# A fused attention and routed feed-forward kernel: new beats for the value pieces and the output chunks in every second unit of the causal stage, and a later beat for one block of weight scaling

## The chip, the cores and the metric

The kernel runs on one core of a Trainium2 chip. Its time is the device time of one execution, in microseconds (us). The engines are PE (TensorE, matmuls and transposes), DVE (VectorE), ACT (ScalarE), POOL (GpSimd) and SP, which here only issues DMAs. Each engine executes its own list of instructions in order and stops at a semaphore wait until another engine has done its part.

## The reference, cut to what matters

```python
x = _layernorm(x + attn(x))      # 8 batches x 1024 tokens x 256 features, 16 heads of 16, causal
x = _layernorm(x + ffn(x))       # windows of 128 tokens with 8 heads, and 256 routed tokens per batch

# attn
xn = (x - mu) / sqrt(var + 1e-6) * ln_g + ln_b
q, k, v = split(xn @ w_qkv.T + b_qkv)
probs = softmax(where(causal, q @ k.T * scale, -inf) / 0.1) * clip(sigmoid(xn @ w_ent.T + b_ent), 0.1, 2.0)
out = ((probs @ v) @ w_out.T + b_out) * 0.1

# ffn (light part): rmsnorm(x, gamma) @ wq, @ wkv; softmax inside each window; @ wo
```

The change lies in `attn`, the causal stage, which takes the first 1393 us of the program.

## The kernel before

**Units and beats.** `causal_attention` computes attention in 16 units. A unit is one batch `b` and one group of 8 heads `hg`; its number is `u = 2 * b + hg`, so an odd unit is a batch's second (`hg == 1`). A step of the program is 96 beats. In a beat `n`, PE makes one block of raw scores for the row maxima (`psS`, L972, always 32 beats or more ahead of the unit's own work) and one block of scores the other way round with the maximum folded in (`psT`, L981, with the mask at L984 on the diagonal). DVE reduces `psS` to a maximum (L751 or L754), and ACT takes the exponential of `psT` into `pf` (L655). Both PSUM tiles have three buffers, so PE may be three beats ahead of either engine. In every eighth beat (6, 14, 22, ..., 62, 70, 78, 86, 94) PE also multiplies two items of probabilities with the values (L953, into `psO`). A program order by hand fixes all of this: every engine runs `for n in range(BEATS)` and looks in tables which further work belongs to a beat.

**The further work on PE.** All of it goes through one PSUM bank, `psM`. A task that writes `psM` first waits until the task before it has been evicted (`task_before`). The kinds are:

- `v0` to `v7` (table `V_SLOT`, odd units only): the values of the next batch, four matmuls in this beat and in the next (L919). DVE adds the bias two beats after the first half: `v0` to `v3` into `vx` (L791), `v4` to `v7` into `vst` (L796, printed as `o_mem`).
- `ot0` to `ot3` (table `OT_SLOT`): four transposes of a finished output chunk (L910). DVE takes the sums' reciprocal one beat later (L726, `orec`) and writes the chunk two beats later (L737, `AO`). `ot3` belongs to the unit before.
- `m0` and `m1` (`M0_SLOT`, `M1_SLOT`): one transpose of the row maxima (L896). DVE copies it one beat later (`mt`, L719), SP stores it to DRAM (L444) and loads it back, spread over `qs` (L447). The maxima of `m0` are needed at beat 0 of the next unit, those of `m1` at beat 48.
- `xt`, `pj`, `at`, `y`: the other projections; their beats in an odd unit (`pj` at 9, 15, 20, 26) are not touched.

In an odd unit before batch 6, DVE has further work too: `bn_stats` for a later batch in beats 62 to 69 (L672), means in 70 to 73 (L679), the normalized input `xn` in 78 to 85 (L688), and the chain for the maxima in 81 to 83.

**The last unit.** In unit 15 (`b = 7, hg = 1`) there are no value pieces and, from beat 32 on, no raw scores. There DVE also prepares the next stage at a fixed beat. `local_inputs.fold` multiplies the weights by gamma (four `tensor_scalar`, L123 and L124) and `local_inputs.scales(v, 0)` makes the scales of the first 512 tokens (L114 to L118). A drain step `(B, 0)` follows, with the projections of the last batch.

```python
                for n in range(BEATS):
                    if (b, hg, n) == (B - 1, 1, 60):
                        local_inputs.fold(v)
                        local_inputs.scales(v, 0)
```

Of the kernel before, what the change touches and what calls it, by code (L numbers as in the profile page):

```python
# [17 lines left out]
B, S, H = 8, 1024, 256  # L18
# [22 lines left out]
def need(eng, sem, value):  # L41

    if isinstance(value, int) and value <= 0:
        return
    eng.wait_ge(sem, value)
# [81 lines left out]
def causal_attention(nc, x, ln_g, ln_b, w_qkvT, b_qkv, w_ent, b_ent, w_outT, b_out, toks_in, stat_dram, part_dram, x1_dram, scol, ident, local_inputs, local_weights):  # L127

    with ExitStack() as ctx:
# [156 lines left out]
        PJ_SLOT = {0: (23, 28, 33, 39), 1: (9, 15, 20, 26)}  # L286
        AT_SLOT = (48, 51, 55, 58)
        Y_SLOT = (66, 71, 76, 81)
        V_SLOT = (40, 44, 49, 55, 65, 71, 76, 81)
        GATE_SLOT, VX0_SLOT, VX1_SLOT = 58, 66, 10  # L290
        OT_SLOT = {0: {45: 3, 61: 0, 89: 1, 92: 2}, 1: {32: 3, 58: 0, 61: 1, 84: 2}}
        M0_SLOT = {0: 87, 1: 87}
        M0_CHAIN, M1_CHAIN = BEATS // 2 + 1 + SHIFT, SHIFT
        CHAIN = {0: (0, 1), 1: (2, 3), 2: (4,)}
        PARTS_OUT = {0: (35, 45), 1: (22, 33)}
# [36 lines left out]
        def tasks(b, hg, mid):  # L332
# [3 lines left out]
            if f["main"]:  # L336
                out[M1_SLOT] = ("m1", 0)
            out.update({s: ("ot", k) for s, k in OT_SLOT[hg].items() if f["tail" if k == 3 else "main"]})
            if f["epi"]:
                out.update({s: ("at", k) for k, s in enumerate(AT_SLOT)})  # L340
                out.update({s: ("y", k) for k, s in enumerate(Y_SLOT)})
            if f["vals"]:
                out.update({s: ("v", k) for k, s in enumerate(V_SLOT)})
            if f["ahead"]:
                out[M0_SLOT[hg]] = ("m0", 0)
            if f["pre"]:
# [38 lines left out]
        def _(sp):  # L385
# [23 lines left out]
            def step(b, hg, mid):  # L409
# [14 lines left out]
                def stacks(half):  # L424

                    if half == 0:
                        need(sp, pt_out, 64 * (u + 3))
                        if mid or u >= 0:
                            need(sp, sc, BEATS * (u + 1))
                    if mid or u >= 0:  # L430
                        need(sp, stc, BEATS * u + BEATS // 2 * (half + 1))
                    hs = slice(4 * half, 4 * half + 4)
                    feats = slice(4 * HD * half, 4 * HD * half + 4 * HD)
                    for s in range(6):
                        rows = slice(HD * s, HD * s + HD)
                        sp.dma_start(qs[hg][rows, hs, :], part_dram[0, Q_SLOT[s], feats, :].rearrange("(h d) t -> d h t", d=HD))\
                          .then_inc(stk[hg][half], 16)
                        sp.dma_start(ks[hg][rows, hs, :], part_dram[1, K_SLOT[s], feats, :].rearrange("(h d) t -> d h t", d=HD))\
                          .then_inc(stk[hg][half], 16)

                def maxima(uu, half):
                    need(sp, m_out, 2 * uu + half + 1)
                    need(sp, m_in, 16 * (2 * uu + half))
                    sp.dma_start(stat_dram[half], mt[:]).then_inc(m_dram, 16)  # L444
                    need(sp, m_dram, 16 * (2 * uu + half + 1))
                    g = hg if half else 1 - hg
                    sp.dma_start(qs[g][QK_ROWS:QK_ROWS + PARTS, 4 * half:4 * half + 4, :],  # L447
                                 stat_dram[half].rearrange("(c h t) k -> c h (t k)", c=PARTS, h=4)).then_inc(m_in, 16)
# [8 lines left out]
                for n in range(BEATS):  # L457
# [14 lines left out]
                    if f["proj"] and n == BEATS // 2:  # L472
                        stacks(0)
                    if f["ahead"] and n == M0_SLOT[hg] + 1:
                        maxima(u + 1, 0)
# [107 lines left out]
        def _(act):  # L583
# [3 lines left out]
            def step(b, hg, mid):  # L587
                f = flags(b, hg, mid)
                u = 2 * b + hg
                for n in range(BEATS):  # L590
# [4 lines left out]
                    if h == 0:  # L595
                        pu, pm = item_back(u, m, AV_LAG + 1)
                        if (f["main"] if m > AV_LAG else f["tail"]) and pm % NCH in CHUNK_ENDS:
# [4 lines left out]
                            act.activation(oT[:, c, :], psO[:], ACT.Copy).then_inc(o_cp, 1)  # L602
                    if f["vals"] and n - 2 in V_SLOT[0:4]:
                        k = V_SLOT.index(n - 2)
                        need(act, v_ps, 8 * (b + 1) + k + 1)
# [54 lines left out]
        def _(v):  # L660
# [30 lines left out]
            def step(b, hg, mid):  # L691
# [24 lines left out]
                def maxima_out(uu, half):  # L716
                    need(v, m_ps, 2 * uu + half + 1)
                    need(v, m_dram, 16 * (2 * uu + half))
                    v.tensor_copy(mt[:], mT).then_inc(m_out, 1)  # L719

                def chunk_sums(k):

                    e = chunk_no(u, k)
                    need(v, ot_ps, e + 1)
                    need(v, o_out, e)
                    v.reciprocal(orec[:], psM[:].rearrange("p (t h c) -> p t h c", t=4, h=4)[:, :, :, HD]).then_inc(o_rec, 1)  # L726

                def chunk_out(k):

                    e = chunk_no(u, k)  # L730
                    uu_hg = hg if k < 3 else 1 - hg
                    qd, c = divmod(k, 2)
                    need(v, o_rec, e + 1)
                    if k == 0 and hg == 0:
                        need(v, at_ps, 4 * b)
                    cols = slice(P * uu_hg + 4 * HD * qd, P * uu_hg + 4 * HD * qd + 4 * HD)
                    v.tensor_tensor(AO[:, 4 * c:4 * c + 4, cols].rearrange("p t (h d) -> p t h d", d=HD),  # L737
                                    psM[:].rearrange("p (t h c) -> p t h c", t=4, h=4)[:, :, :, 0:HD],
                                    orec[:].unsqueeze(3).to_broadcast([P, 4, 4, HD]), ALU.mult).then_inc(o_out, 1)

                for n in range(BEATS):
                    if (b, hg, n) == (B - 1, 1, 60):
                        local_inputs.fold(v)
                        local_inputs.scales(v, 0)
                    if f["ahead" if n >= SHIFT else "main"]:
# [7 lines left out]
                        else:  # L753
                            v.tensor_reduce(m2[:, i, j, c:c + 1], psS[:, ns % 3, 0:w], AX.X, ALU.max).then_inc(mx, 1)  # L754
                    if n - 1 in OT_SLOT[hg] and f["tail" if OT_SLOT[hg][n - 1] == 3 else "main"]:
                        chunk_sums(OT_SLOT[hg][n - 1])
                    if n - 2 in OT_SLOT[hg] and f["tail" if OT_SLOT[hg][n - 2] == 3 else "main"]:
                        chunk_out(OT_SLOT[hg][n - 2])
                    if f["main"] and n - M1_CHAIN in CHAIN:
# [4 lines left out]
                    if f["ahead"] and n - M0_CHAIN in CHAIN:  # L764
                        for stage in CHAIN[n - M0_CHAIN]:
                            maxima(u + 1, 0, stage)
                    if f["ahead"] and n == M0_SLOT[hg] + 1:
                        maxima_out(u + 1, 0)
# [6 lines left out]
                    if not mid and (b, hg, n) == (-1, 1, 0):  # L775
# [3 lines left out]
                        v.tensor_scalar(bo[:], bo[:], 0.1, None, ALU.mult).then_inc(bo_ok, 1)  # L779
                    if f["vals"] and n - 2 in V_SLOT:  # L780

                        k = V_SLOT.index(n - 2)
                        g, t = divmod(k, 4)
# [86 lines left out]
            for t in range(NT):  # L870
                normalized(0, 0, t)
            every_step(v, step)

        @block.tensor
# [1384 lines left out]
```

## Time and profile before

| | |
|---|---|
| median of 3 runs | 2559.23 us (2557.7 to 2571.57) |
| the profiled execution, its own time | 2562.39 us |
| its span (first to last instruction) | 2560.7 us |
| causal stage | 0 to 1393 us of the span |
| odd unit 3 / odd unit 5 / odd unit 7 | 79.18 / 80.79 / 80.82 us |
| even unit 8 | 83.21 us |
| busy in the span | PE 91%, DVE 72%, ACT 57%, POOL 25% |
| mean granted clock of PE | 0.974 of full speed |

A unit is taken here from its first raw score (beat 0) to the next one's. The busy shares are means over stages of different kinds. What decides about a moved task is which engine was waiting at that beat, and for what.

### The profile page before, as it was taken

How to read it: one execution, taken by the hardware profiler on the slowest of the kernel's cores; microseconds unless marked ns; L12 is line 12 of the kernel's file. 1: busy time of each engine (PE TensorE's matmuls, PEld its weight loads, DVE VectorE, ACT ScalarE, POOL GpSimd, SP SyncE). 2: the span in 40 equal slices, each digit the busy share in tenths (PEclk: the TensorE clock that was granted, in tenths of full speed). 3: DMA queues.
4: the chain of work that ended last, by engine and by line, in shares of the span. 5: the costliest groups of instructions: out<-in, count | busy, mean ns of one | idle time of the engine just before them, and what ended most of it. 6: DMA issues, size and time to landing. Idle time of an engine off the chain costs nothing. (4 is left out here: it accounts for less than half of the span.)

```text
span 2560.7 us, 42698 instructions
## 1 busy us (share of the span) xinstructions
PE 2333.6 (91%) x14763; PEld 1288.5 (50%) x14763; DVE 1836.3 (72%) x5284; ACT 1464.0 (57%) x3272; POOL 640.8 (25%) x559
## 2 busy tenths in 40 slices
PE   5899999999989999999986999999999987999994
PEld 2344444544444444445443566666666654555552
DVE  4877788787878878887773567676767863477676
ACT  2365676666666667666573466666664223565552
POOL 4100222211212112031121122222212135345613
PEclk8899999999999999999998999999999998999998
DMA  7543544426344453434412000000000003333323
GB/s 131 104 76 48 105 81 80 80 51 109 74 78 79 65 102 75 67 71 73 93 35 73 18 9 10 16 9 17 9 17 9 1 11 102 91 84 89 89 59 91
DMA packets 138565, 159.17 MB, mean 62 GB/s; under 512 B 23218, under 2 KB 108637, under 8 KB 138256
## 3 DMA queue, kind: packets, MB, share of 16 engines
q1 hardware_dynamic: 129136, 141.66, 27.7%
q0 software_dynamic: 9216, 14.78, 3.1%
q8 instruction: 119, 1.95, 0.4%
q14 instruction: 94, 0.77, 0.1%
HBM read 105.18 MB, written 61.74 MB: 65 GB/s over the span
## 5 line engine op out<-in xcount | busy, mean ns | idle before, releaser
L655 ACT ACTIVATE pf<-psT 128x512 f32<-128x512 f32 (+3 forms) x1536 | 671.8, 496 | 388.7 <-PE psT L984 295.7
L751 DVE CUSTOM_DVE_ANT_0 psS<-psS,mask_qk 128x128 f32<-128x128 f32 (+3 forms) x1024 | 495.1, 499 | 206.7 <-PE psS L972 203.7
L972 PE MATMUL psS<-ks,qs 96*128 96x512 bf16 (+3 forms) x1536 | 507.2, 334 | 40.6 <-DVE m L751 22.1
L981 PE MATMUL psT<-qs,ks 99*128 99x512 bf16 (+3 forms) x1536 | 494.4, 330 | 12.6 <-ACT pf L655 11.1
L754 DVE TENSOR_REDUCE m<-psS 128x1 f32<-128x512 f32 x512 | 350.3, 684 | 44.4 <-PE psS L972 41.3
L953 PE MATMUL psO<-pf,vx 128*32 128x512 f32 (+3 forms) x3072 | 294.6, 502 | 0.0
L972 PEld LDWEIGHTS psS<-ks,qs 96*128 96x128 bf16 x1536 | 150.9, 98 | 273.2 <-issue 93.9
L1472 POOL TENSOR_TENSOR l_pn<-l_pr,l_rs 128x1024 f32<-128x1024 f32 x64 | 121.4, 1897 | 549.4 <-DVE l_rs L1684 549.4
L984 PE MATMUL psT<-mask_kq,ident_b 128*128 128x128 bf16 x1024 | 224.8, 222 | 0.0
L981 PEld LDWEIGHTS psT<-qs,ks 99*128 99x128 bf16 x1536 | 151.4, 99 | 121.4 <-ACT pf L655 74.3
L1441 POOL DMA_INDIRECT chosen_scratch<-h_xb,rowT x128 | 129.8, 1014 | 119.3 <-DVE h_xb L1859 73.7
L953 PEld LDWEIGHTS psO<-pf,vx 128*32 128x32 f32 x3072 | 81.1, 111 | 138.1 <-issue 77.0
L751 DVE DVE_READ_ACCUMULATOR2_ANT m<- 128x1 f32 x1024 | 143.9, 140 | 0.0
L928 PE MATMUL psM<-x_mem,q_mem 128*128 128x512 f32 x244 | 131.9, 626 | 10.6 <-DVE rest L818 10.6
L1539 ACT ACTIVATE l_pT<-l_psP 128x512 f32<-128x512 f32 x128 | 69.5, 595 | 115.8 <-PE l_psP L2023 114.0
L1875 DVE TENSOR_REDUCE h_nm<-h_psS 128x1 f32<-128x512 f32 x128 | 82.2, 684 | 74.4 <-PE h_psS L2134 74.4
L984 PEld LDWEIGHTS psT<-mask_kq,ident_b 128*128 128x128 bf16 x1024 | 101.9, 100 | 62.9 <-issue 3.7
L2066 PE MATMUL l_psYZ<-o_mem,l_aT 128*128 128x256 f32 x512 | 126.2, 390 | 4.7 <-DVE l_aT L1816 4.2
L1672 DVE TENSOR_REDUCE l_nmax<-l_psS 128x8 f32<-128x1024 f32 x64 | 78.3, 1223 | 65.7 <-PE l_psS L1990 65.7
L1978 PE MATMUL l_psX<-l_xhT,kv_mem 128*128 128x512 f32 x256 | 123.1, 605 | 0.0
L2066 PEld LDWEIGHTS l_psYZ<-o_mem,l_aT 128*128 128x128 f32 x512 | 97.9, 194 | 49.6 <-issue 21.5
L1978 PE MATMUL l_psX<-l_xhT,q_mem 128*128 128x512 f32 x256 | 121.4, 609 | 1.3 <-DVE l_xhT L1668 1.3
(283 smaller groups left out, 4081.5 us busy)
## 6 DMA issues: line engine op xcount, KB each, us to landing
qs<-part_scratch SPq DMA_DIRECT2D x192, 128.0 KB, 6.2
ks<-part_scratch SPq DMA_DIRECT2D x192, 128.0 KB, 6.8
part_scratch<-qp SPq DMA_DIRECT2D x32, 384.0 KB, 2.6
part_scratch<-kp SPq DMA_DIRECT2D x32, 384.0 KB, 3.4
kv_mem<-in_L_attn_x_dram SPq DMA_DIRECT2D x8, 1024.0 KB, 12.7
xres<-in_L_attn_x_dram SPq DMA_DIRECT2D x8, 1024.0 KB, 15.6
x_scratch<-xn SPq DMA_DIRECT2D x32, 256.0 KB, 2.1
x_mem<-x_scratch SPq DMA_DIRECT2D x16, 512.0 KB, 3.9
```

Source lines behind the costliest of these rows:

```text
L655: act.activation(pf[:, m % RING, h, 0:w], psT[:, n % 3, 0:w], ACT.Exp, scale=SCALE).then_inc(ex, 1)
L751: v.tensor_tensor_reduce(out=psS[:, ns % 3, 0:w], in0=psS[:, ns % 3, 0:w], in1=mask_qk[:, 512 - w:512], scale=1.0, scalar=-3e38, op0=ALU.a ...
L754: v.tensor_reduce(m2[:, i, j, c:c + 1], psS[:, ns % 3, 0:w], AX.X, ALU.max).then_inc(mx, 1)
L928: last = pe.matmul(to, wqk[:, part, col:col + P], xnT[:, part, 512 * half:512 * half + 512], start=part == 0, stop=part == 1)
L953: last = pe.matmul(psO[VP * h:VP * h + VP, a - 512 * c:512], vx[g][:, j, 4 * qd + h, :], pf[:, pm % RING, h, 0:w], start=j == 0, stop=j == ...
L972: pe.matmul(psS[:, ns % 3, 0:w], qs[g1][0:QK_ROWS, i, P * j:P * j + P], ks[g1][0:QK_ROWS, i, a:a + w], start=True, stop=True).then_inc(sc, 1)
L981: last = pe.matmul(psT[:, n % 3, 0:w], ks[hg][:, i, P * j:P * j + P], qs[hg][:, i, a:a + w], start=True, stop=not diag)
L984: last = pe.matmul(psT[:, n % 3, 0:P], ident_b[:], mask_kq[:], start=False, stop=True)
L1441: pool.indirect_dma_start(out=chosen[b][:, :], out_offset=bass.IndirectOffsetOnAxis(ap=rowT[:, at:at + 1], axis=0), in_=xb[b % 2][:, c, :] ...
L1472: pool.tensor_tensor(pn[:], l_pr[:], l_rs[:, 1, :].unsqueeze(2).to_broadcast([P, FH, P]), ALU.mult).then_inc(s_n, 1)
L1978: last = pe.matmul(out, lhs, rhs, start=kt == 0, stop=kt == KT - 1)
L2066: last = pe.matmul(psY, l_aT[:, ft, :], lw_o[:, ft, :], start=ft == 0, stop=ft == FT - 1)
```

## The change

The change moves work to other beats and alters no instruction.

```diff
-        V_SLOT = (40, 44, 49, 55, 65, 71, 76, 81)
+        V_SLOT = (41, 45, 50, 54, 67, 71, 76, 80)
         GATE_SLOT, VX0_SLOT, VX1_SLOT = 58, 66, 10
-        OT_SLOT = {0: {45: 3, 61: 0, 89: 1, 92: 2}, 1: {32: 3, 58: 0, 61: 1, 84: 2}}
-        M0_SLOT = {0: 87, 1: 87}
+        OT_SLOT = {0: {45: 3, 61: 0, 89: 1, 92: 2}, 1: {32: 3, 59: 0, 63: 1, 90: 2}}
+        M0_SLOT = {0: 87, 1: 86}
...
                 for n in range(BEATS):
-                    if (b, hg, n) == (B - 1, 1, 60):
+                    if (b, hg, n) == (B - 1, 1, 72):
                         local_inputs.fold(v)
                         local_inputs.scales(v, 0)
```

So the tasks on `psM` in an odd unit stood at beats 32 `ot3`, 37 `m1`, 40, 44, 49, 55 `v0`-`v3`, 58 `ot0`, 61 `ot1`, 65, 71, 76, 81 `v4`-`v7`, 84 `ot2`, 87 `m0`. Now they stand at 32, 37, 41, 45, 50, 54, 59 `ot0`, 63 `ot1`, 67, 71, 76, 80, 86 `m0`, 90 `ot2`.

The first place is PE in unit 7 around `ot1`, whose instruction is L910. Before, beats 61 and 62:

```order
L972 MATMUL psS<-ks,qs 128x128
L981 MATMUL psT<-qs,ks 128x128
L984 MATMUL psT<-mask_kq,ident_b 128x128
L910 MATMUL psM<-ident,oT 128x128 x4
L972 MATMUL psS<-ks,qs 128x512
L981 MATMUL psT<-qs,ks 128x128
L984 MATMUL psT<-mask_kq,ident_b 128x128
L953 MATMUL psO<-pf,vx 32x512 x4
L953 MATMUL psO<-pf,vx 32x384 x4
```

The same engine and unit in the changed kernel, beats 62 and 63:

```order
L972 MATMUL psS<-ks,qs 128x512
L981 MATMUL psT<-qs,ks 128x128
L984 MATMUL psT<-mask_kq,ident_b 128x128
L953 MATMUL psO<-pf,vx 32x512 x4
L953 MATMUL psO<-pf,vx 32x384 x4
L972 MATMUL psS<-ks,qs 128x256
L981 MATMUL psT<-qs,ks 128x128
L984 MATMUL psT<-mask_kq,ident_b 128x128
L910 MATMUL psM<-ident,oT 128x128 x4
```

`ot1` stood ahead of the product with the values (L953) and now stands behind it, four beats after `ot0` instead of three.

The second place is PE at the end of the same unit. Before, from `ot2` at beat 84 to `m0` (L896) at beat 87:

```order
L910 MATMUL psM<-ident,oT 128x128 x4
L972 MATMUL psS<-ks,qs 128x128
L981 MATMUL psT<-qs,ks 128x384
L984 MATMUL psT<-mask_kq,ident_b 128x128
L972 MATMUL psS<-ks,qs 128x512
L981 MATMUL psT<-qs,ks 128x384
L984 MATMUL psT<-mask_kq,ident_b 128x128
L953 MATMUL psO<-pf,vx 32x512 x8
L972 MATMUL psS<-ks,qs 128x256
L981 MATMUL psT<-qs,ks 128x384
L984 MATMUL psT<-mask_kq,ident_b 128x128
L896 MATMUL psM<-ident_b,mp 96x128
```

In the changed kernel, beats 86 and 87:

```order
L972 MATMUL psS<-ks,qs 128x512
L981 MATMUL psT<-qs,ks 128x384
L984 MATMUL psT<-mask_kq,ident_b 128x128
L953 MATMUL psO<-pf,vx 32x512 x8
L896 MATMUL psM<-ident_b,mp 96x128
L972 MATMUL psS<-ks,qs 128x256
L981 MATMUL psT<-qs,ks 128x384
L984 MATMUL psT<-mask_kq,ident_b 128x128
```

`ot2` is gone from ahead of these rows (it comes in beat 90, three beats further down), and `m0` has moved up by one beat.

The third place is DVE in the last unit, behind the reciprocal (L726) of `ot0`. Before:

```order
L726 RECIPROCAL orec<-psM 128x16
L123 TENSOR_SCALAR q_mem<-q_mem,l_gamma 128x512
L124 TENSOR_SCALAR kv_mem<-kv_mem,l_gamma 128x1024
L123 TENSOR_SCALAR q_mem<-q_mem,l_gamma 128x512
L124 TENSOR_SCALAR kv_mem<-kv_mem,l_gamma 128x1024
L114 TENSOR_SCALAR l_rn<-l_rn 128x4
L116 RECIPROCAL l_rn<-l_rn 128x4
L118 TENSOR_SCALAR l_rn<-l_rn 128x4
L737 TENSOR_TENSOR AO<-psM,orec 128x4x64
```

And in the changed kernel:

```order
L726 RECIPROCAL orec<-psM 128x16
L737 TENSOR_TENSOR AO<-psM,orec 128x4x64
L726 RECIPROCAL orec<-psM 128x16
L737 TENSOR_TENSOR AO<-psM,orec 128x4x64
L123 TENSOR_SCALAR q_mem<-q_mem,l_gamma 128x512
L124 TENSOR_SCALAR kv_mem<-kv_mem,l_gamma 128x1024
L123 TENSOR_SCALAR q_mem<-q_mem,l_gamma 128x512
L124 TENSOR_SCALAR kv_mem<-kv_mem,l_gamma 128x1024
L114 TENSOR_SCALAR l_rn<-l_rn 128x4
L116 RECIPROCAL l_rn<-l_rn 128x4
L118 TENSOR_SCALAR l_rn<-l_rn 128x4
```

The seven instructions stood between the reciprocal and the eviction of `ot0`; they now follow the evictions of `ot0` and of `ot1`.

## Rows read from the trace of the kernel before

**Rows 1.** The page's busy times over the whole span.
```profile
PE 2333.6 (91%) x14763; PEld 1288.5 (50%) x14763; DVE 1836.3 (72%) x5284; ACT 1464.0 (57%) x3272; POOL 640.8 (25%) x559
```
**Rows 2.** Units 3, 5 and 7: window and length, busy times (counts), clock, DMA.
```profile
336.10:415.28 79.18, 73.67 (x550) 37.95 (x548) 63.86 (x220) 49.52 (x112) 8.37 (x7) 1.00 0.40 62
498.67:579.46 80.79, 75.28 (x549) 38.57 (x547) 64.05 (x220) 49.57 (x112) 8.38 (x7) 0.98 0.39 61
662.33:743.15 80.82, 73.83 (x550) 37.93 (x547) 64.63 (x222) 49.81 (x113) 8.38 (x7) 1.00 0.39 63
```
**Rows 3.** PE timeline of unit 7: start, us, instruction, [idle before, releaser].
```profile
697.31 0.71 PE L919 MATMUL psM<-wv,x_mem 128*128 128x129 f32 x4 [0.38 <-DVE vx L791]
...
708.63 0.66 PE L910 MATMUL psM<-ident,oT 128*128 128x128 f32 x4 [0.36 <-DVE vx L791]
...
711.41 0.66 PE L910 MATMUL psM<-ident,oT 128*128 128x128 f32 x4 [1.23 <-DVE AO L737]
...
717.77 0.28 PE L972 MATMUL psS<-ks,qs 96*128 96x256 bf16 x1 [0.35 <-DVE m L754]
...
718.76 0.34 PE L972 MATMUL psS<-ks,qs 96*128 96x384 bf16 x1 [0.49 <-DVE m L751]
...
732.55 0.66 PE L910 MATMUL psM<-ident,oT 128*128 128x128 f32 x4 [1.63 <-DVE o_mem L796]
...
743.15 0.39 PE L972 MATMUL psS<-ks,qs 96*128 96x512 bf16 x1 [1.48 <-DMA qs<-max_scratch]
```
**Rows 4.** PE groups of the causal stage: count, busy, mean ns, idle before.
```profile
L919 PE MATMUL psM<-wv,x_mem 128*128 128x128 f32 (+1 forms) x512 | 85.2, 290 | 3.9 <-DVE vx L791 3.5 <-DVE o_mem L796 0.4
...
L910 PE MATMUL psM<-ident,oT 128*128 128x128 f32 x256 | 43.6, 296 | 36.3 <-DVE AO L737 19.5 <-DVE o_mem L796 10.3 <-DVE mt L719 3.3
```
**Rows 5.** DVE timeline of unit 7: beats 59, 63, 63, 83.
```profile
709.54 0.70 DVE L751 CUSTOM_DVE_ANT_0 psS<-psS,mask_qk 128x512 f32<-128x512 f32 x1 [0.41 <-PE psS L972]
...
714.64 0.42 DVE L737 TENSOR_TENSOR AO<-psM,orec 128x256 f32<-128x256 f32 x1
...
714.98 0.41 DVE L672 BATCH_NORM_STATS2 stats<-kv_mem 128x6 f32<-128x256 f32 x1
...
731.04 0.69 DVE L751 CUSTOM_DVE_ANT_0 psS<-psS,mask_qk 128x512 f32<-128x512 f32 x1
```
**Rows 6.** SP timeline at the end of unit 7: the maxima's store and load.
```profile
737.37 0.32 SPq L444 DMA_DIRECT2D max_scratch<-mt  x1
740.78 0.25 SPq L447 DMA_DIRECT2D qs<-max_scratch  x1
```
**Rows 7.** DVE timeline of unit 15, around the weight scaling.
```profile
1339.80 1.85 DVE L123 TENSOR_SCALAR q_mem<-q_mem,l_gamma 128x512 f32<-128x512 f32 x1
...
1342.23 0.47 DVE L123 TENSOR_SCALAR q_mem<-q_mem,l_gamma 128x512 f32<-128x512 f32 x1
...
1343.77 0.42 DVE L737 TENSOR_TENSOR AO<-psM,orec 128x256 f32<-128x256 f32 x1
```
**Rows 8.** PE timeline of unit 15: a value product, then around `ot1`.
```profile
1332.34 1.71 PE L953 MATMUL psO<-pf,vx 128*32 128x512 f32 x16
...
1344.24 1.11 PE L910 MATMUL psM<-ident,oT 128*128 128x128 f32 x4 [3.84 <-DVE AO L737]
...
1345.50 2.56 PE L953 MATMUL psO<-pf,vx 128*32 128x512 f32 x16
```
**Rows 9.** Two stretches at the end of unit 5, columns as in rows 2.
```profile
565.60:569.02 3.42, 1.79 (x13) 1.13 (x12) 3.42 (x16) 1.75 (x4) 0.00 (x0) 1.00 0.00 0
569.02:572.43 3.41, 3.41 (x18) 1.68 (x22) 2.46 (x8) 0.98 (x2) 0.00 (x0) 0.50 0.02 5
```
**Rows 10.** POOL and DVE timelines at two places: both engines at once.
```profile
86.34 1.90 POOL L549 TENSOR_TENSOR vx<-o_mem,gate 128x1024 f32<-128x1024 f32 x1 [6.41 <-DVE o_mem L796]
...
86.78 1.60 DVE L688 TENSOR_SCALAR xn<-kv_mem,mv,rstd 128x256 f32<-128x256 f32 x1
...
1336.84 4.52 POOL L534 TENSOR_TENSOR xres<-xres,bo 128x2048 f32<-128x2048 f32 x1 [2.12 <-DMA xres<-in_L_attn_x_dram]
```

## The prediction, made before the run

> **What bounds the kernel now.** I first read the page's busy times [rows 1]: PE is busy in 91% of the span, DVE in 72%. That makes PE the engine whose idle time is worth money, but it is a mean over three stages, and the change is in the first. So I cut the causal stage into units and asked for the busy times of each [rows 2]. In unit 3 PE is busy for 73.67 of 79.18 us and DVE for 63.86: some 5.5 us of PE's time are open, and no other engine is near full. Units 5 and 7 are 1.6 us longer, for two different reasons that return below: in unit 5 the clock is 0.98, in unit 7 it is 1.00 but PE is idle longer.
>
> Then I asked for PE's timeline through unit 7 and noted each row with an idle time in brackets [rows 3]. The reader is to see three kinds. Four of the waits stand before a task on `psM` and end with the eviction of the task before: 0.38 us at `v1` (beat 44), 0.36 at `ot0` (58), 1.23 at `ot1` (61), 1.63 at `ot2` (84). Together 3.60 us. Two stand before raw scores (beats 69 and 70, 0.35 and 0.49) and end with a reduction: DVE was three beats behind. One stands at beat 0 of unit 8, 1.48 us, and ends with the DMA that brings the maxima back. The pattern repeats: the groups of the whole stage [rows 4] give 10.3 us of waits for `o_mem` before L910, which is 6 x 1.63 and one of 0.51 in unit 13 (no `xn` or `bn_stats` work is left for DVE there), and 3.5 us for `vx` before L919, about seven of 0.38 and a longer one in the warm-up unit. Units 1, 3, 5, 7, 9 and 11 are alike, so the sum needs one of them, unit 13, the warm-up unit -1 and unit 15.
>
> The dearest single wait is in unit 15. DVE scales the weights between the reciprocal and the eviction of `ot0` [rows 7], from 1339.80 to 1343.77; PE stands before `ot1` for 3.84 us [rows 8].
>
> **The change in a steady odd unit (six of them).** No instruction is added, so PE's busy time stays and only waits can change. A `psM` task waits when PE reaches it before DVE has reached the beat of the previous eviction. Beats between two tasks help, and a beat with a value product (1.71 us of PE work [rows 8], nothing for DVE) helps most.
>
> - `v1`, 44 to 45. `v0` moves too, so the distance stays four beats with no value product between. The 0.38 us [rows 3] stays, and can grow by about one short beat since DVE now has a wide reduction (0.70 us [rows 5]) ahead of the eviction of `v0`. Bounds 0 and 1.1 (0.38 + 0.70); I take 0.6, nearer the old row. `v2` and `v3` keep a value product ahead of them (beats 46, 54): 0.
> - `ot0`, 58 to 59: five beats after `v3` instead of three. The 0.36 goes.
> - `ot1`, 61 to 63: four beats after `ot0`, with the product of beat 62 between. The 1.23 goes. PE now comes to beat 62 about 1.5 us sooner, and DVE, which had idled there (0.41 in beat 59 alone [rows 5]), doesn't; I put 0.2 us for raw scores of beat 62 that wait for the reduction of 59. Bounds 0 and 0.7, one reduction.
> - `v4`, 65 to 67: it had the product of beat 62 between itself and `ot1` and waited for nothing. Now it stands four beats behind `ot1`, with none. In those beats DVE has three reductions, the eviction (0.42), and a `bn_stats` of 0.41 in each [rows 5]. This is a new wait: DVE needs about 3.1 us (3 x 0.55 for reductions of mixed width, 3 x 0.33 net of overlap for `bn_stats`, 0.25 and 0.33 for reciprocal and eviction), PE about 2.3 for four short beats and the four transposes. So 0.8 us. The same backlog of DVE caused the 0.35 + 0.49 at beats 69 and 70 [rows 3]; with PE held back at 67 these go. Net 0.
> - `v5`, 71: four beats after `v4` instead of six, with a product between: 0.1.
> - `ot2`, 84 to 90. The 1.63 us goes at beat 84. DVE is late there (`xn` and the maxima's chain, no idle row from beat 79 on), so PE doesn't run free: it will stop at beat 86, whose raw scores need the reduction of beat 83. In the old timeline that reduction ends at 731.73 [rows 5], 0.8 us before `ot2` could start (732.55), and the eviction of `v7`, now in beat 82, pushes it by 0.33. PE has 0.8 us of work in beats 84 and 85 besides. So a wait of about 0.95 us stays of 1.63. `ot2` itself costs the same 0.5 us of PE's time in beat 90.
>
> Waits that go: 0.38 + 0.36 + 1.23 + 0.84 + 1.63 = 4.44. Waits that come: 0.6 + 0.2 + 0.8 + 0.1 + 0.95 = 2.65. Gain 1.8 us per unit, **10.8 us** in six. With every new wait at its lower bound (none but 0.8 and 0.95) it is 2.7 per unit; with `v1` at 1.1, beat 62 at 0.7 and `v4` at 1.2 it is 0.4.
>
> **Unit 13**: 0.36 + 1.23 + 0.51 go, 0.2 to 0.4 come: **1.7 us**.
>
> **The maxima at beat 0.** `m0` is one beat earlier and `ot2` now lies between it and the unit's end, so the trip to DRAM has about 0.8 us more. In unit 7 the store was issued at 737.37 and the load at 740.78, 3.4 us later [rows 6], and PE waited 1.48 us; of the odd units only this one waited. I take half of it back, **0.8 us** (bounds 0 and 1.48). In the warm-up unit -1 DVE is the bound and PE waits for this DMA too; one reduction less ahead of the copy gives **0.7 us**.
>
> **Unit 15.** The 3.84 us go: when `ot1` comes, the eviction of `ot0` follows its reciprocal at once. In the stall's wake PE ran at half clock: `ot1` took 1.11 us for 0.66 elsewhere [rows 3, 8], the product behind it 2.56 for 1.71 [rows 8]. Without the stall these 1.3 us go as well: **5.1 us**, bounds 3.8 (the clock falls anyway) and 5.4. The seven moved instructions cost nothing: from the eviction of `ot1` to `ot2`, some 15 us later, DVE has no other work. Without that cover they would cost what they cost now. Nothing of the next stage waits for them before 1393 us.
>
> **The sum**: 10.8 + 1.7 + 0.8 + 0.7 + 5.1 = 19.1 us. The profiled execution took 2562.4 us, so it would take 2543.3; it lies 3.2 us above the median of the runs, 2559.2. The forecast for the median is 2559.2 - 19.1 = **2540 us**, 0.75% faster. What a measurement of this kernel can tell from no change is about 0.5%, 12.8 us: the border is 2546.4.
>
> **The rivals.**
>
> *The clock drops go too (faster still).* At the end of unit 5 PE was busy for 1.79 of 3.42 us, in and around the wait at `ot2`, and then got half clock for 3.41 us [rows 9]: 1.2 GHz instead of 2.4. Units 5 and 3 differ by 80.79 - 79.18 = 1.6 us [rows 2], the price of one drop. Three of the seven odd units pay it. If a wait of 0.95 us in place of 1.63 no longer brings one on, 3 x 1.6 = 4.8 us more are gained, about 2535 us, and with `v1` free of its wait 2531. Against it: the stretch stays thin, and drops can fall in units that had none, four more at most, +6.4 us. The Trainium skill says in "TensorE: Matmul & The Clock Gate", "What's actually happening", that the throttled clock is the default and activity releases it; rows 9 agree. By that rule fewer waits can only help the clock, and the sum would be 19.1 + 4.8 = 23.9 us.
>
> *DVE takes it all back (no measurable change).* DVE is busy for 63.9 of 79.2 us [rows 2] and no row of its timeline in beats 64 to 78 shows idle time. If PE, released from `psM` waits, only meets the three-buffer limit instead, a steady unit gains 0.4 us (the lower bound above) or nothing, and what remains is unit 15 with about 5 to 8 us: 2551 to 2554 us. For it: two of the seven waits in rows 3 are of this kind already. Against it: a value product (1.71 us of PE work with nothing for DVE [rows 8]) comes once in eight beats, and DVE catches up in it.
>
> *Unit 15 stays as long (ACT paces it).* If the exponentials bound that unit, the 5.1 us shrink to about 1: 2544 us. Against it: a stall of PE of 3.84 us is longer than three buffers can hide.
>
> *Slower, through POOL and DVE.* A `tensor_scalar` of DVE beside a running POOL instruction is long: `xn` took 1.60 us while POOL worked on `vx` [rows 10], and the first scaling took 1.85 us beside POOL's addition on `xres` while its twin took 0.47 [rows 7, 10]. Each such meeting costs 1.2 to 1.4 us. If the new beats made the `xn` block of an odd unit run into POOL's products, it would be paid there. To turn 19 us of gain into a loss of 12.8, it takes 32 us, 24 meetings in 7 units, more than three per unit; POOL has but one product of 1.90 us near. A loss is therefore unlikely. The Trainium skill, "SBUF — State Buffer", "Who interferes with whom", says that such a DVE instruction and POOL share a pair of ports as an exclusive lock, and the one that comes later waits; the trace agrees. By that rule alone the moved scaling would be 1.4 us shorter, hidden either way.
>
> **How the numbers follow.** The forecast's mechanism with a gain of 13 to 24 us: 0.60, with its own range 2535 to 2546. Clock drops go too: 0.13, about 2533. DVE takes it back, in part or fully: 0.20, about 2549 in the middle. ACT paces unit 15: 0.04. Slower: 0.03. The range has to take in the clock's case and most of the second: 2530 to 2552. Faster by over 0.5%: 0.60 + 0.13 + 0.04 and a little of the second, 0.79; within 0.5%: 0.18; slower: 0.03.
>
> **What would show it.** PE's timeline of the new unit 7: no wait at `ot0` (beat 59) and `ot1` (63), 0.4 to 0.8 us at `v1`, a new wait for `AO` at `v4` (67), and at beat 86 a wait of raw scores for L751 where the 1.63 for `o_mem` was. Steady odd units without a drop of about 77.4 us instead of 79.2, even units unchanged. In unit 15 no wait at L910 above 0.5 us, L123 at 0.47 both times. The causal stage ends at about 1374 instead of 1393 us, and the stages behind it keep their length. The forecast is wrong if the even units grow, if the DMA of the maxima comes so late that PE waits for it after every odd unit, or if the wait at `v4` is over 2 us.

## The result, and the profile after

The changed kernel takes **2537.63 us**, the median of five runs (2536.11 to 2541.54), against 2559.23 before (2556.35 to 2571.57, five runs of it beside these). The ratio is 0.9917, with a 95% interval of 0.990 to 0.9934: 21.6 us faster. The forecast was 2540. The profiled executions lie further apart, 2562.39 us before and 2537.63 after, with spans of 2560.7 and 2535.9: 24.8 us are to be accounted for.

The page's busy times, which answer to [rows 1], show the same work in a shorter span:

```profile
PE 2328.9 (92%) x14763; PEld 1289.2 (51%) x14763; DVE 1832.7 (72%) x5284; ACT 1460.0 (58%) x3272; POOL 639.5 (25%) x559
```

The changed kernel by windows, columns as in [rows 2]: units 3, 5 and 7, then the even unit 4, unit 15 with the drain behind it, and the two later stages.

```profile
329.23:406.12 76.89, 73.53 (x549) 38.05 (x547) 63.43 (x220) 48.98 (x112) 8.37 (x7) 1.00 0.41 64
487.91:564.80 76.89, 73.52 (x550) 38.05 (x547) 63.42 (x220) 48.97 (x112) 8.36 (x7) 1.00 0.42 64
649.26:726.15 76.89, 73.53 (x549) 38.07 (x547) 63.41 (x220) 48.96 (x112) 8.37 (x7) 1.00 0.41 64
...
406.12:487.91 81.79, 76.31 (x550) 39.62 (x548) 66.00 (x218) 58.00 (x148) 24.58 (x22) 1.00 0.52 99
...
1281.08:1367.33 86.25, 64.60 (x473) 29.27 (x470) 39.28 (x139) 49.90 (x135) 15.31 (x19) 0.92 0.08 26
...
1367.33:2098.86 731.53, 697.69 (x4138) 447.47 (x4138) 500.59 (x960) 377.99 (x673) 168.85 (x114) 0.99 0.07 19
2098.86:2535.90 437.04, 394.58 (x1888) 212.93 (x1888) 278.04 (x779) 225.31 (x522) 193.68 (x194) 0.95 0.34 84
```

The same last three windows of the kernel before:

```profile
1305.15:1394.69 89.54, 65.02 (x473) 29.52 (x470) 40.45 (x139) 49.82 (x135) 15.25 (x19) 0.93 0.08 25
...
1394.69:2126.18 731.49, 699.24 (x4138) 448.43 (x4138) 500.46 (x960) 378.00 (x673) 169.02 (x114) 0.98 0.06 19
2126.18:2560.70 434.52, 389.11 (x1888) 209.12 (x1888) 278.03 (x779) 225.19 (x522) 194.93 (x194) 0.96 0.34 84
```

The three odd units, 79.18, 80.79 and 80.82 us before, are alike now. PE is busy for 73.5 us of each, about as in units 3 and 7 before (unit 5 had a stretch at half clock), so what went is waiting and that stretch. The middle stage begins 27.4 us sooner and has kept its length. The last stage, which no edit touches, is 2.5 us longer at a granted clock of 0.95 instead of 0.96.

PE's timeline of the changed unit 7, against [rows 3]: `v1`, `ot0`, the raw scores of beat 62, `ot1`, `v4`, the raw scores of 70 and 86, `m0`, `ot2`.

```profile
684.64 0.71 PE L919 MATMUL psM<-wv,x_mem 128*128 128x129 f32 x4 [0.56 <-DVE vx L791]
...
695.92 0.66 PE L910 MATMUL psM<-ident,oT 128*128 128x128 f32 x4
...
697.52 0.39 PE L972 MATMUL psS<-ks,qs 96*128 96x512 bf16 x1 [0.34 <-DVE m L751]
...
699.84 0.60 PE L910 MATMUL psM<-ident,oT 128*128 128x128 f32 x4
...
702.69 0.71 PE L919 MATMUL psM<-wv,x_mem 128*128 128x128 f32 x4 [0.55 <-DVE AO L737]
...
704.61 0.34 PE L972 MATMUL psS<-ks,qs 96*128 96x384 bf16 x1 [0.15 <-DVE m L751]
...
718.02 0.39 PE L972 MATMUL psS<-ks,qs 96*128 96x512 bf16 x1 [0.98 <-DVE m L751]
...
720.41 0.26 PE L896 MATMUL psM<-ident_b,mp 128*96 128x128 bf16 x1
...
721.96 0.60 PE L910 MATMUL psM<-ident,oT 128*128 128x128 f32 x4
```

The three chunks wait for nothing. What is left stands at `v1`, at `v4`, and before raw scores, which wait for a reduction. The groups of the stage, as in [rows 4], give the total: waits before L910 fell from 36.3 us to 11.2, those before L919 rose from 3.9 to 10.8.

```profile
L919 PE MATMUL psM<-wv,x_mem 128*128 128x128 f32 (+1 forms) x512 | 88.1, 297 | 10.8 <-DVE vx L791 5.4 <-DVE AO L737 3.6 <-DVE o_mem L796 1.8
...
L910 PE MATMUL psM<-ident,oT 128*128 128x128 f32 x256 | 39.9, 278 | 11.2 <-DVE AO L737 7.1 <-DVE mt L719 3.2 <-ACT oT L602 0.8
```

Unit 15 on PE, `ot0`, a value product, `ot1`, and the product of beat 78, against [rows 8]:

```profile
1315.68 0.61 PE L910 MATMUL psM<-ident,oT 128*128 128x128 f32 x4
...
1316.57 1.71 PE L953 MATMUL psO<-pf,vx 128*32 128x512 f32 x16
...
1318.34 0.60 PE L910 MATMUL psM<-ident,oT 128*128 128x128 f32 x4
...
1326.27 3.29 PE L953 MATMUL psO<-pf,vx 128*32 128x512 f32 x16
```

The 3.84 us before `ot1` are gone: beats 61 to 64 take 2.54 us instead of 8.00. But beats 64 to 95 take 20.42 instead of 18.51, 1.9 us more. The windows around beat 78 explain most of it:

```profile
1322.40:1326.30 3.90, 2.75 (x16) 0.72 (x13) 0.00 (x0) 3.78 (x9) 0.00 (x0) 1.00 0.00 0
1326.68:1330.09 3.41, 3.41 (x18) 0.72 (x11) 0.00 (x0) 0.69 (x2) 0.00 (x0) 0.50 0.02 5
```

PE, busy for 2.75 of 3.90 us, then had half clock, 1.2 GHz, for 3.41 us, and the product took 3.29 us for about 1.7. That is 1.6 us of the 1.9. The other 0.3 belongs to the new place of `ot2`: without such a drop beats 64 to 95 take 18.51 us in the four kernels with `ot2` at 84, and 18.83 in four of the five with it at 90.

The whole account, before to after, by the starts of the units (the warm-up's start differs by 0.7 us between the two executions and is in no row):

| part | before | after | gain |
|---|---|---|---|
| unit 0 | 76.13 | 74.17 | 2.0 |
| units 1, 3, 5, 7, 9, 11 | 481.58 | 461.37 | 20.2 |
| units 2 to 12, even | 497.97 | 497.88 | 0.1 |
| unit 13 | 76.82 | 75.42 | 1.4 |
| unit 14 | 77.87 | 76.76 | 1.1 |
| unit 15 and drain | 89.54 | 86.25 | 3.3 |
| middle stage | 731.49 | 731.53 | 0.0 |
| last stage | 434.52 | 437.04 | -2.5 |

With the 0.7 us of the start against it, that is 24.8 us.

### The profile page after: what moved, and what is told of

Its sections match the earlier page's. It is cut to its first block and busy times, and to the rows that moved or that the text cites. A ratio compares the mean times of both kernels' runs of the same rounds, so it can differ in the third digit from the quotient of the medians.

```text
span 2535.9 us, 42698 instructions
## 1 busy us (share of the span) xinstructions
PE 2328.9 (92%) x14763; PEld 1289.2 (51%) x14763; DVE 1832.7 (72%) x5284; ACT 1460.0 (58%) x3272; POOL 639.5 (25%) x559
## 5 line engine op out<-in xcount | busy, mean ns | idle before, releaser
L953 PE MATMUL psO<-pf,vx 128*32 128x512 f32 (+3 forms) x3072 | 292.7, 499 | 0.0
L953 PEld LDWEIGHTS psO<-pf,vx 128*32 128x32 f32 x3072 | 80.7, 110 | 133.8 <-issue 79.4
```

The source lines that it names most:

```text
L953: last = pe.matmul(psO[VP * h:VP * h + VP, a - 512 * c:512], vx[g][:, j, 4 * qd + h, :], pf[:, pm % RING, h, 0:w], start=j == 0, stop=j == ...
```

## Experiments

Each expectation below says what a theory gives for its run. Theory A is mostly that a task on `psM` waits by its distance in beats to the previous eviction in DVE's list, and rival B that something else sets the pace, such as DVE's own load; what each says in a run stands in its expectation. Lengths of units are read from one trace of each kernel. Ratios are to the kernel before, with 95% intervals.

**The scaling alone.** The kernel before, with one edit:

```diff
-                    if (b, hg, n) == (B - 1, 1, 60):
+                    if (b, hg, n) == (B - 1, 1, 72):
```

> The kernel before with the weight scaling at beat 72 of the last unit, all tables as they were. Theory A (the wait of 3.84 us at ot1 in unit 15 is worth its length plus the half clock behind it): no wait there, 3.5 to 5.3 us less from the first beat of unit 15 to the end of the causal stage, all other units as before; time 0.9980 to 0.9986 of before. Rival B (ACT paces unit 15, so the wait was free): under 1.5 us less, ratio 0.9994 or more.

Measured: 2553.92 us, 0.9984 (0.9971 to 0.9997), about 4 us. Beats 61 to 64 of unit 15 fell from 8.00 to 2.75 us, and beats 64 to 95 grew from 18.51 to 20.07. Unit 15 is 3.6 us shorter, as theory A said. The odd units stayed at 79.2 us, or 80.8 to 81.2 with a clock drop or a wait for the maxima. PE's timeline of this kernel in unit 15 has the value product of beat 78 about twice as long as the 1.71 us of [rows 8], as in the changed kernel:

```profile
1347.33 3.27 PE L953 MATMUL psO<-pf,vx 128*32 128x512 f32 x16
```

Removing the wait works; in this trace the clock takes part of it back a dozen beats later.

**The tables alone.** The changed kernel, with the scaling back in beat 60:

```diff
-                    if (b, hg, n) == (B - 1, 1, 72):
+                    if (b, hg, n) == (B - 1, 1, 60):
```

> The changed kernel with the scaling back at beat 60. Theory A: steady odd units of 76.9 us (79.2 before), no drop of the clock at their ends; the wait of about 3.8 us is back in unit 15 (now before ot1 at beat 63, behind the value product of 62, so perhaps 2 us only). Ratio 0.992 to 0.995. Rival B (most of the gain of the whole change is the scaling in unit 15): ratio 0.997 or more.

Measured: 2535.97 us, 0.9915 (0.9892 to 0.9938), not to be told from the changed kernel's 0.9917. Theory A had expected the wait in unit 15 back, and it did not come: beats 61 to 64 took 2.53 us. This kernel's DVE timeline in unit 15 says why. The second scaling of `q_mem`, then the reciprocal and eviction of `ot0`:

```profile
1307.06 0.47 DVE L123 TENSOR_SCALAR q_mem<-q_mem,l_gamma 128x512 f32<-128x512 f32 x1
...
1319.45 0.26 DVE L726 RECIPROCAL orec<-psM 128x16 f32<-128x16 f32 x1 [5.04 <-PE psM L910]
1319.74 0.42 DVE L737 TENSOR_TENSOR AO<-psM,orec 128x256 f32<-128x256 f32 x1
```

In the kernel before, `ot0` stood at 58 and its reciprocal stood ahead of the scaling, so the scaling could run only after PE had done `ot0`. With `ot0` at 59 the reciprocal stands behind the scaling, and DVE, which has nothing else, runs it 12 us ahead. So with the new tables the scaling no longer stands between the two, wherever `ot1` is. That the place between them is what costs, the next run shows.

**The scaling between reciprocal and eviction.** The changed kernel, with the scaling in beat 61, where it has the same neighbours as in the kernel before:

```diff
-                    if (b, hg, n) == (B - 1, 1, 72):
+                    if (b, hg, n) == (B - 1, 1, 61):
```

> The changed kernel with the scaling at beat 61, which puts it between the reciprocal of ot0 (beat 60) and its eviction. Theory A (at beat 60 it costs nothing once ot0 stands at 59, because DVE is idle and runs it ahead of the reciprocal; only a place between reciprocal and eviction costs): ot1 at beat 63 waits 1 to 3 us for AO, beats 61 to 64 take 3.5 to 5.5 us instead of 2.5. Rival B (the value product of beat 62 covers it wherever it stands): under 0.5 us of wait.

Measured: 2540.48 us, 0.9926 (0.990 to 0.9953). Beats 61 to 64 took 4.18 us, as theory A said. Its PE timeline before `ot1` of unit 15:

```profile
1323.02 0.66 PE L910 MATMUL psM<-ident,oT 128*128 128x128 f32 x4 [1.43 <-DVE AO L737]
```

And DVE's, the reciprocal, a scaling and the eviction:

```profile
1319.41 0.26 DVE L726 RECIPROCAL orec<-psM 128x16 f32<-128x16 f32 x1 [12.31 <-PE psM L910]
...
1319.59 0.83 DVE L123 TENSOR_SCALAR q_mem<-q_mem,l_gamma 128x512 f32<-128x512 f32 x1
...
1322.55 0.42 DVE L737 TENSOR_TENSOR AO<-psM,orec 128x256 f32<-128x256 f32 x1
```

The wait is back, with 1.43 us instead of 3.84: `ot1` stands a value product later than it did, and the scaling met less of POOL's work (0.83 us where [rows 7] has 1.85). From the kernel of the preceding experiment this one differs only in the beat of the scaling, 61 for 60, so its position in DVE's list is the cause of the wait. How the smaller size divides between the two was not measured apart.

**`v4` back to 65.** The changed kernel:

```diff
-        V_SLOT = (41, 45, 50, 54, 67, 71, 76, 80)
+        V_SLOT = (41, 45, 50, 54, 65, 71, 76, 80)
```

> The changed kernel with v4 at beat 65 as it was, two beats behind ot1 at 63. Theory A (a task on psM waits by its distance in beats to the one before it, because PE must let DVE catch up): the wait at v4 grows from 0.55 to 1.6 to 2.0 us, and a steady odd unit is 0.8 to 1.4 us longer than 76.9, 6 to 9 us in all. Rival B (DVE is the bound between beats 62 and 78, and every wait there is only a form of it): the wait moves from beats 67 and 70 to 65, and the unit stays within 0.3 us of 76.9.

Measured: 2538.2 us, 0.9916 (0.989 to 0.9942); odd units 77.7 us, 0.8 more. PE's timeline at `v4`:

```profile
710.17 0.71 PE L919 MATMUL psM<-wv,x_mem 128*128 128x128 f32 x4 [1.43 <-DVE AO L737]
```

The wait is 1.43 us two beats behind `ot1` and 0.55 (and 0.15 at beat 70) four beats behind it. Theory A holds, though its wait came out below the 1.6 to 2.0 us expected. Some 6 us in seven units is less than the comparison of whole runs can tell; the trace tells it.

**The end of the odd unit, in three steps.** First `ot2` and `m0` alone, in the changed kernel:

```diff
-        OT_SLOT = {0: {45: 3, 61: 0, 89: 1, 92: 2}, 1: {32: 3, 59: 0, 63: 1, 90: 2}}
-        M0_SLOT = {0: 87, 1: 86}
+        OT_SLOT = {0: {45: 3, 61: 0, 89: 1, 92: 2}, 1: {32: 3, 59: 0, 63: 1, 84: 2}}
+        M0_SLOT = {0: 87, 1: 87}
```

> The changed kernel with ot2 at beat 84 and m0 at 87 as they were (v7 stays at 80, so ot2 is four beats behind it instead of three). Theory A (DVE is the bound between beats 79 and 86, whoever waits): about 0.7 us of wait at ot2 and 0.3 us at the scores of 86, together as much as the 0.97 at 86 now, and the unit within 0.4 us of 76.9; the move of ot2 itself gave little, the gain at the end of the unit is from v7 at 80. Rival B (ot2's place was what counted): a wait of 1.2 us or more at ot2 and a unit of 77.8 us or more. On the clock: if the long wait of 1.63 us before ot2 brought on the drops at the ends of odd units, there are none here.

Measured: 2535.48 us, 0.9916 (0.9889 to 0.9944). The window of unit 3, and PE's timeline of unit 7 at `ot2` and at beat 0 of unit 8:

```profile
329.81:406.90 77.09, 73.82 (x550) 37.98 (x547) 63.57 (x220) 49.19 (x112) 8.36 (x7) 1.00 0.40 64
```

```profile
718.20 0.66 PE L910 MATMUL psM<-ident,oT 128*128 128x128 f32 x4 [0.59 <-DVE o_mem L796]
...
728.53 0.39 PE L972 MATMUL psS<-ks,qs 96*128 96x512 bf16 x1 [1.18 <-DMA qs<-max_scratch]
```

A steady odd unit is only 0.2 us longer. At beat 84 `ot2` waits for 0.59 us, not 1.63, and the raw scores of 86 for nothing. So with `v7` at 80 the old place of `ot2` costs little, as theory A said.

Second, the beat of `v7` as well, that is the kernel just shown with:

```diff
-        V_SLOT = (41, 45, 50, 54, 67, 71, 76, 80)
+        V_SLOT = (41, 45, 50, 54, 67, 71, 76, 81)
```

> The changed kernel with v7 at 81, ot2 at 84 and m0 at 87 as they were before: the end of an odd unit is the old one, its middle the new one. Theory A (v7 three beats ahead of ot2 makes the wait): 1.3 to 1.7 us of wait before ot2, steady odd units 0.9 to 1.3 us longer than 76.9, and with them drops of the clock are back at the ends of some odd units (three of seven had one before, none of 28 in the four profiles with the new end). Rival B (the drops went because the units' length fell out of step with the clock's rhythm): the longer wait is there, but no drop stands at the end of an odd unit.

Measured, one run: 2547.3 us. The 1.63 us are back:

```profile
405.20 0.95 PE L910 MATMUL psM<-ident,oT 128*128 128x128 f32 x4 [1.63 <-DVE o_mem L796]
```

The windows of unit 3 and of unit 5 of this kernel, and those before and behind the end of that wait in unit 3:

```profile
336.07:415.78 79.71, 75.40 (x550) 38.61 (x547) 63.76 (x220) 49.20 (x112) 8.36 (x7) 0.98 0.39 62
498.97:577.06 78.09, 73.78 (x549) 38.02 (x547) 63.56 (x220) 49.16 (x112) 8.36 (x7) 1.00 0.40 63
...
401.80:405.20 3.40, 1.77 (x13) 1.00 (x10) 3.40 (x17) 1.86 (x4) 0.00 (x0) 1.00 0.01 2
405.40:408.80 3.40, 3.40 (x18) 1.56 (x21) 2.40 (x8) 0.98 (x2) 0.00 (x0) 0.50 0.00 0
```

An odd unit takes 78.09 us, 1.0 more than in the preceding experiment, and one of the seven has a clock drop like that of [rows 9], for 1.6 us more. With the 79.18 us of the kernel before this splits the gain of a steady odd unit: 1.1 us from the new beats in its middle, 1.0 from `v7`, and 0.2 from `ot2` and `m0` once `v7` has moved.

Third, only `v7` from 81 to 80 in the kernel before:

```diff
-        V_SLOT = (40, 44, 49, 55, 65, 71, 76, 81)
+        V_SLOT = (40, 44, 49, 55, 65, 71, 76, 80)
```

> The kernel before with one number changed: v7 at beat 80 instead of 81. Theory A (at the end of an odd unit v7's distance to ot2 is what counts, not ot2's own place): the wait of 1.63 us before ot2 falls to about 0.6, a steady odd unit without a drop of the clock takes 77.9 to 78.3 us (79.2 before), no drops at the ends of odd units, ratio 0.994 to 0.997. Rival B (the whole table has to move together): the unit stays at 78.9 us or more.

Measured: 2548.15 us, 0.9963 (0.9949 to 0.9977). The wait at `ot2` is 0.59 us and a steady odd unit 78.17 instead of 79.18. One number in one table, a beat more between `v7` and `ot2`, is worth 1.0 us per unit. Two odd units still have a clock drop, now in their middle, around the 1.23 us wait at `ot1`.

The counterpart, `ot2` and `m0` moved and `v7` left at 81, was not run. So `v7` is enough to end most of the wait; it is not shown to be needed for it.

**More room in the odd unit.** The changed kernel:

```diff
-        V_SLOT = (41, 45, 50, 54, 67, 71, 76, 80)
+        V_SLOT = (41, 46, 51, 55, 69, 73, 77, 81)
...
-        OT_SLOT = {0: {45: 3, 61: 0, 89: 1, 92: 2}, 1: {32: 3, 59: 0, 63: 1, 90: 2}}
+        OT_SLOT = {0: {45: 3, 61: 0, 89: 1, 92: 2}, 1: {32: 3, 60: 0, 64: 1, 90: 2}}
```

> The changed kernel with the odd unit's tasks spread further: v at 41, 46, 51, 55, 69, 73, 77, 81, ot0 at 60, ot1 at 64. Theory A (a wait on psM goes when a value product or five beats stand between): the 0.56 at v1 and the 0.55 at v4 go, 0.3 to 1.2 us less per odd unit than 76.9, ratio to before about 0.989. Rival B (DVE is the bound in both stretches): the waits move to raw scores and the unit stays within 0.2 us.

Measured: 2534.21 us, 0.9907 (0.989 to 0.9924); odd units 77.0 us, no gain there. PE's timeline of its unit 7 shows the waits that came for those at `v1` and `v4`:

```profile
687.77 0.34 PE L972 MATMUL psS<-ks,qs 96*128 96x384 bf16 x1 [0.28 <-DVE m L751]
...
705.74 0.28 PE L972 MATMUL psS<-ks,qs 96*128 96x256 bf16 x1 [0.53 <-DVE m L754]
...
718.40 0.71 PE L919 MATMUL psM<-wv,x_mem 128*128 128x128 f32 x4 [0.51 <-DVE o_mem L796]
```

Here rival B holds: most of the waits stand before raw scores, because DVE is behind, and spreading these tasks further gives nothing.

**The same idea in the even unit.** The changed kernel, its tasks `ot3`, `ot1` and `m0` of an even unit moved apart:

```diff
-        OT_SLOT = {0: {45: 3, 61: 0, 89: 1, 92: 2}, 1: {32: 3, 59: 0, 63: 1, 90: 2}}
-        M0_SLOT = {0: 87, 1: 86}
+        OT_SLOT = {0: {43: 3, 61: 0, 85: 1, 92: 2}, 1: {32: 3, 59: 0, 63: 1, 90: 2}}
+        M0_SLOT = {0: 88, 1: 86}
```

> The changed kernel with the even unit's chunks moved too: ot3 at 43 instead of 45, ot1 at 85 instead of 89, m0 at 88 instead of 87. Theory A: the waits of 0.61 at beat 48, 0.41 at 89 and 0.85 at 92 go, some new wait of 0.3 comes, even units are 1.0 to 1.8 us shorter, ratio to before about 0.987. Rival B (these waits are DVE's or ACT's backlog under another name): even units within 0.4 us of the changed kernel's.

Measured: 2525.99 us, 0.9874 (0.9856 to 0.9892). Unit 4 took 80.53 us instead of 81.79, and the other even units 1.1 to 1.7 less, as theory A said:

```profile
406.59:487.12 80.53, 76.45 (x549) 39.67 (x547) 65.60 (x219) 57.91 (x148) 24.59 (x22) 1.00 0.51 100
```

**And once more.** That kernel, with `m1` and the next tasks of the even unit one beat later:

```diff
-        M1_SLOT = 37
+        M1_SLOT = 38
...
-        PJ_SLOT = {0: (23, 28, 33, 39), 1: (9, 15, 20, 26)}
+        PJ_SLOT = {0: (23, 28, 33, 40), 1: (9, 15, 20, 26)}
...
-        OT_SLOT = {0: {43: 3, 61: 0, 85: 1, 92: 2}, 1: {32: 3, 59: 0, 63: 1, 90: 2}}
+        OT_SLOT = {0: {44: 3, 61: 0, 85: 1, 92: 2}, 1: {32: 3, 59: 0, 63: 1, 90: 2}}
```

> The even-spread kernel with m1 at beat 38 instead of 37, pj3 at 40 and ot3 at 44 in even units. Theory A (m1 stands behind the eviction of pj2 by distance, four beats with no value product between in an even unit): the waits of 0.5 to 1.4 us before m1 shrink by 0.4 us or more, since the value product of beat 38 now stands ahead, even units 0.4 to 1.2 us shorter, ratio to before 0.984 to 0.987. Rival B (m1 waits for the chain ACT, DVE, POOL of the projections, which is late by itself): even units within 0.2 us.

Measured: **2519.89 us, 0.9855** (0.984 to 0.9871), the fastest of all and below the changed kernel's interval. Theory A holds only in part. No wait is left at `m1`, but unit 4 takes 80.28 us, 0.25 less, and apart from units 6 and 10 only units 0, 8 and 12 gained the 0.4 us expected. The waits partly moved instead of going, as this one at `ot3` shows:

```profile
441.40 0.66 PE L910 MATMUL psM<-ident,oT 128*128 128x128 f32 x4 [0.71 <-DVE rest L818]
```

Units 6 and 10 gained 2.0 and 1.7 us, most of which is a clock drop that each had in the trace of the preceding kernel and has no longer.

## Why the prediction was right, and where it was wrong

**The total and the main mechanism held**: 2537.6 for a forecast of 2540, inside the range, and the waits on `psM` are most of what the change removed. That the two numbers lie so close is in part luck; between the traces the gain was 24.8 us, for 19.1. The sum left out 4.8 us of clock drops in odd units and 3.1 of units 0 and 14; against it came 1.8 less in unit 15, 1.4 less in the warm-up unit and 2.5 more in the last stage.

**The steady odd unit: the named waits held, the unit gave a little more.** Forecast were 4.44 us of waits that go and 2.65 that come; what came is 0.56 at `v1` (forecast 0.6), 0.34 at beat 62 (0.2), 0.55 at `v4` (0.8), 0.15 at 70 (0), 0 at `v5` (0.1) and 0.98 at 86 (0.95), together 2.58. That makes 1.9, against the 1.8 forecast. (For `v4` the terms written down add up to 3.22 us of DVE, not 3.1, and so to a wait of 0.9.) The unit gave 79.18 - 76.89 = 2.29, since its small unnamed gaps shrank by 0.3 and PE's busy time by 0.14. The term was 10.8 us and the share without clock and DMA came to 13.7.

**The step on `ot2` left out what `v7` does.** The prediction gave the end of the 1.63 us wait to `ot2`'s move to 90 and treated `v7` only as a burden on DVE. The runs show that `v7` is enough: 1.63 becomes 0.59 by `v7` at 80 alone, in the kernel before, and with `ot2` and `m0` put back only 0.2 us of a steady unit is lost. Whether `ot2`'s move alone would have done as much is open.

The 0.95 us for beat 86, measured as 0.98, was a lucky size. Its written terms, 1.63 - 0.8 + 0.33 - 0.8, give 0.36. The step that was off is the 0.8 us of PE's work in beats 84 and 85: the matmuls of beat 84 stood ahead of `ot2` already, and what is left takes 0.28 us in the changed kernel. There PE comes to beat 86 at 718.02 - 0.98 = 717.04, and the reduction that it needs ends at 717.90:

```profile
717.21 0.69 DVE L751 CUSTOM_DVE_ANT_0 psS<-psS,mask_qk 128x512 f32<-128x512 f32 x1
```

In the kernel before PE came to `ot2` at 730.92 and this reduction ended at 731.73, 0.81 us later. Now it is 0.86 us: the eviction of `v7` delays DVE by 0.33 us, about as much as PE's work delays PE.

**The clock drops in odd units went**, which the prediction had as a rival with a chance of 0.13 and left out of its sum: 3 x 1.6 = 4.8 us. By the rule in the Trainium skill, "TensorE: Matmul & The Clock Gate", "What's actually happening", fewer waits could only help; in the odd units the traces agree, with no drop in seven. Elsewhere drops came and went: units 2, 4 and 8 had one before and none now, units 6 and 10 the other way round.

**Unit 15 gave 3.3 us for 5.1, under the lower bound of 3.8.** The beats around the wait gave 5.5 us, the stall and the half clock in its wake included, as forecast. Then a drop fell on the product of beat 78 and cost 1.6 us, and `ot2` at 90, which the prediction did not charge to this unit, cost 0.3. The drop does not belong to the change: the kernels of `v4` back to 65 and of the even unit have the same lists in unit 15 and no drop at beat 78. The latter's unit 15 with the drain takes 84.62 us, 4.9 less than before:

```profile
1273.42:1358.04 84.62, 62.90 (x472) 29.08 (x470) 39.12 (x139) 50.07 (x136) 15.32 (x19) 0.93 0.08 26
```

Of the ten kernels without the 3.84 us wait, three had that drop in their trace. So the term was sized about right, and the 1.6 us are a matter of the traced execution.

What failed is the cause that the term was given to. The move of the scaling is not needed beside the new tables: with `ot0` at 59 and the scaling at 60 there is no wait either. Only without the tables does it pay by itself, about 4 us. The order of DVE's list shows this, before any run.

**The warm-up unit's 0.7 us did not come.** The DMA of the maxima made PE wait for 0.83 us at beat 0 instead of 1.47, but PE had waited more for DVE before it. The changed kernel's PE timeline at `v7`, `m0` and beat 0:

```profile
82.77 0.71 PE L919 MATMUL psM<-wv,x_mem 128*128 128x128 f32 x4 [1.17 <-DVE o_mem L796]
...
88.61 0.31 PE L896 MATMUL psM<-ident_b,mp 128*96 128x128 bf16 x1 [1.05 <-DVE mp L713]
...
95.46 0.61 PE L972 MATMUL psS<-ks,qs 96*128 96x512 bf16 x1 [0.83 <-DMA qs<-max_scratch]
```

An earlier beat for `m0` is no earlier time where its operand `mp`, which DVE makes, sets it. From beat 76 to the unit's end it took 16.99 us, for 16.90.

**The maxima at unit 8 gave 1.5 us, not the 0.8 taken**, the upper bound: the wait is gone whole, and the last section shows what went with it. But the prediction stopped at the start of unit 8, and most of the gain is lost again behind it. Less the 1.6 us of a clock drop where it has one, unit 8 takes 81.4 to 82.0 us in the five kernels that have this wait, and 82.4 to 83.2 in the five others with the same even unit. The changed kernel's unit 8 waits for 2.1 us at `m1` (beat 37) and the raw scores ahead of it, where the kernel before waited for 0.9. Unit 13 gave 1.4 for 1.7.

**The even units** were forecast unchanged. Their sum is, but by a cancellation: three of units 2 to 12 had a clock drop before and two have one now, some 1.6 us less, and unit 8 has the longer waits just named. Units 0 and 14 gained 2.0 and 1.1, where one stretch of 3.4 us at half clock less fell in each. The stage ended at 1367 us, the forecast being 1374.

**The last stage**, forecast unchanged, is 2.5 us longer. This is no cost of the change as far as the traces tell. From the first matmul of the middle stage (L1968) to the end the instructions are the same in all twelve kernels, and the twelve traces took 1163.2 to 1166.0 us for them; the kernel before lies near the low end (1163.4), the changed one at the high end, and the one with `v7` alone moved took 1165.9.

**The rivals**: "DVE takes it all back" did not come true for this change, yet the next step, more room in the odd unit, met that limit. ACT did not pace unit 15, whose beats 61 to 64 shrank by 5.5 us, and no loss through POOL was seen.

## What to carry to other kernels

Where two engines work through lists in order and share one bank, read each wait as the distance from a task to the eviction before it, and try both ends: moving the waiting task (`v4` from 65 to 67 gave 0.8 us per unit) or the task whose eviction it waits for (`v7` from 81 to 80 gave 1.0). When the waits stand at ordinary work instead of at the shared bank, the other engine's backlog is the bound and more room gives nothing there; the neighbouring unit may still have some, worth 0.4% here with the first step, and 0.6% with both, of which fewer clock drops are a part. And for helper work put into such a list, read what stands on either side of it after the change: one beat more, 61 instead of 60, made a wait of 1.43 us where there was none, and the same place in the kernel before cost 3.84. And a single trace has clock drops that the next kernel with the same instructions in that unit does not have, so compare units without a drop before you judge a term by it.

## What the runs showed of the hardware

Clock drops follow waits, but not by their length alone. In kernels that kept the 1.63 us wait at `ot2` or the 1.23 us at `ot1` (before, scaling alone, the restored end, `v7` alone), 8 of 28 odd units had a stretch of 3.4 us at half clock, 1.6 us each. In the other eight kernels none of 56 had, though one of these waits for 1.43 us at `v4`. Neither the length nor the beat of a wait told which unit would have one. In even units every one of the twelve kernels has drops, at beats 36 to 38 or 92, and again not in all: in the changed kernel PE waits for 0.38 and 1.40 us around `m1` of unit 6 and a drop follows; in unit 8 it waits for 0.68 and 1.40 and none does.

The trip of the maxima to DRAM at the end of unit 7 fell into two groups. With `m0` at 87 in odd units it took 3.2 to 3.6 us from the issue of the store to that of the load, in five kernels; with `m0` at 86 it took 1.45 in seven. SP's timeline of the changed kernel, for the 3.41 us of [rows 6]:

```profile
721.41 0.31 SPq L444 DMA_DIRECT2D max_scratch<-mt  x1
722.87 0.25 SPq L447 DMA_DIRECT2D qs<-max_scratch  x1
```

The profile's view of the DMA queues (packets, MB, share of the 16 DMA engines) shows what else was under way between the two issues. In the kernel before, 737.37 to 740.78:

```profile
q1 hardware_dynamic: 112, 0.02, 3.8%
q8 instruction: 1, 0.02, 1.8%
```

In the changed kernel, 721.41 to 722.87:

```profile
q1 hardware_dynamic: 112, 0.02, 8.1%
```

The 112 packets are the store. The one on q8, which the profile calls an instruction queue, is of 16 KB and has nothing to do with the maxima. In all five slow kernels such a packet starts 0.96 to 1.63 us behind the store's issue, in none of the seven fast ones does it fall between the two. This holds beyond unit 7: the twelve traces have 384 such trips, of which 277 took 1.44 to 1.48 us and 107 took 1.65 to 3.63. In 105 of the 107 a packet on an instruction queue (q8 or q14) was under way between the issues, and in 259 of the 277 none was. So the beat of `m0` seems to have helped by what the trip no longer met. No run moved the instruction packets alone: this is a strong association and not a shown cause.
